# Routing, a routed feed-forward and its two neighbours interleaved in a four-layer block, and the gate spread of two feed-forwards in one matmul

### What is the reference?

```python
x = x + L1_xattn(layernorm(x), ctx, ctx, mask, bias)        # 16 heads of 8
# L1_ffn: 8 experts of 64, two chosen per token, one shared expert of 128
scores = sigmoid(xf @ gate_w.T + lb_bias)
topw, topi = top_k(scores, 2); topw = topw / (topw.sum(-1) + 1e-8)
for e in range(8):
    m = topi == e; sel = m.any(-1)
    wmean = (topw * m).sum() / max(m.sum(), 1)              # one mean gate per expert, over ALL tokens
    out += where(sel, mlp_e(xf) * wmean, 0)                 # silu(x@gw.T) * (x@uw.T) @ dw.T
x = x + out + mlp_shared(xf)
x = x + L2_xattn(layernorm(x), ctx, ctx)                    # retention with decay
x = x + L2_ffn(layernorm(x))                                # 16 experts of 64, gates per token, and a shared one
```

### What does the change do?

Attention 1, feed-forward 1 and retention are given hooks into each other. Inside attention 1 each finished batch gets its norm, two batches later in the loop its transposes, and on GpSimd its fp16 halves; the weights' halves are made on GpSimd too. The routing is a class with two parts, 12 tiles inside the last batch of attention and 4 tiles behind it. A new feed-forward 1 takes the shared expert of all chunks first, then the routed pairs; the spreading matrix is ones and zeros, in one fp16 pass, and the mean gates multiply the rows of the second weights (in place, 4 tiles of 128x128). After each chunk the next norm's statistics, scaling and the first two query rotations run on VectorE, and retention's keys on GpSimd. In feed-forward 2 the two fp16 passes of the spread become one matmul over 64 rows (high halves in rows 0 to 15, low in 32 to 47), with the unused rows set to zero. Retention's buffers are placed anew, and one semaphore increment of experts 0 moves to an earlier place.

```diff
-        def narrow_attention(layer, nm, late=(), ahead=None):
+        class Gate:
...
+            PARTS = ((0, 12), (12, TILES))
+            CHOSEN = 3
...
+            def choose(self, v, h):
...
+                c.settle()
+                c.step(v.tensor_copy(indexf[:, T, :], index[:, T, :]))
+                c.step(v.tensor_tensor(wsum[:, T], top8[:, T, 0], top8[:, T, 1], ALU.add)).settle()
...
+                c.step(v.tensor_tensor(C, slots, wide(indexf[:, T, 0]), ALU.is_equal))
+                c.step(v.tensor_tensor(Hh, slots, wide(indexf[:, T, 1]), ALU.is_equal)).settle()
+                c.step(v.tensor_tensor(G, C, wide(wk[:, T, 0]), ALU.mult))
+                c.step(v.tensor_tensor(Hw, Hh, wide(wk[:, T, 1]), ALU.mult)).settle()
+                c.step(v.tensor_tensor(G, G, Hw, ALU.add))
+                v.tensor_tensor(C, C, Hh, ALU.add).then_inc(g_ready, 1)
+                v.wait_ge(g_ready, self.base["ready"] + h + 1)
+                c.settle()
...
+        def narrow_attention(layer, nm, late=(), ahead=None, after=None, lead=None):
...
                 for b in range(B):
                     for k in range(QK):
                         split_(b, k)
+                    if after and b == 1:
+                        lead.weights(g)
+                    if after and b >= 2:
+                        after.power(g, b - 2, b - 1)
+                    if after and b >= 3:
+                        lead.halves(g, b - 3)
+                if after:
+                    lead.halves(g, B - 3)
+                    for b in (B - 2, B - 1):
+                        after.power(g, b, b + 1)
+                        lead.halves(g, b)
...
                 for u in range(B * PER_BATCH):
                     b, n = divmod(u, PER_BATCH)
                     weigh(u)
+                    if after and b >= 2 and n == 2:
+                        after.turn(pe, b - 2, b - 1, bank[TR])
+                    if after and b >= 2 and n == 3:
+                        pe.wait_ge(nrm_xt, after.ready(b - 2))
...
+                    if after and b == B - 1 and n == 3:
+                        pe.wait_ge(x_done, x0 + B - 2)
+                        lead.gate.logits(pe, 0, bank[PR])
...
                 for part in range(2):
                     mix(B * GROUPS - 1, part)
+                if after:
+                    after.turn(pe, B - 2, B - 1, bank[TR])
                 out(B - 1)
...
+                    if after and b >= 2 and n == 2:
+                        after.copy(act, b - 2, b - 1, bank[TR])
...
+                if after:
+                    lead.gate.exps(act, 0)
+                    after.copy(act, B - 2, B - 1, bank[TR])
...
+                    if after and b >= 2 and n == 1:
+                        after.scale(v, b - 2, b - 1)
...
+                    if after and b and n == 7:
+                        v.wait_ge(x_done, x0 + b)
+                        after.stats(v, b - 1, b)
+                    if after and b == B - 1 and n == 4:
+                        lead.gate.scores(v, 0, bank[PR])
+                if after:
+                    after.scale(v, B - 2, B - 1)
+                    lead.gate.top(v, 0)
                 norm_out(B - 1)
+                if after:
+                    lead.gate.places(v, 0, 8)
                 out(B - 1)
+                if after:
+                    v.wait_ge(x_done, x0 + B)
+                    after.stats(v, B - 1, B)
+                    lead.gate.places(v, 8, 12)
+                    after.scale(v, B - 1, B)
...
+        FeedLead = namedtuple("FeedLead", "gate weights halves programs")
+        def routed_feed_forward(layer, nm, after, ahead):
...
+            E, NT = E1, 5
...
+            LAG = 2
...
+            inners = [(c, routed) for c in range(CHUNKS)] + [(c, t) for c in range(CHUNKS) for t in range(routed)]
+            downs = [(c, t) for c in range(CHUNKS) for t in [routed] + list(range(routed))]
...
+                for w, to in ((wg, wg16), (wu, wu16)):
+                    flat = w.rearrange("p t c -> p (t c)")
+                    g.tensor_tensor(flat, flat, scale_col[:, 0:1].to_broadcast([P, NT * P]), ALU.mult).then_inc(s["w16"], 1)
+                    g.wait_ge(s["w16"], at + 1)
+                    g.tensor_copy(to[:, 0, :], flat).then_inc(s["w16"], 1)
+                    g.wait_ge(s["w16"], at + 2)
+                    g.tensor_tensor(to[:, 1, :], flat, to[:, 0, :], ALU.subtract).then_inc(s["w16"], 1)
+                    at += 3
...
+            def halves(g, k):
+                cols = slice(k * S, (k + 1) * S)
+                g.wait_ge(nrm_xt, nm.ready(k))
+                g.tensor_copy(x16[:, 0, cols], xn_t[:, cols]).then_inc(s["x16"], 1)
+                g.wait_ge(s["x16"], 2 * k + 1)
+                g.tensor_tensor(x16[:, 1, cols], xn_t[:, cols], x16[:, 0, cols], ALU.subtract).then_inc(s["x16"], 1)
...
+                def inner(m):
...
+                        pe.wait_ge(s["hidden"], m - 1)
+                    if t < routed:
+                        gate.ready(pe, c)
...
+                    for b0, w16 in ((0, wg16), (2, wu16)):
+                        for k, (w, xk) in enumerate(PASSES):
+                            last = pe.matmul(bank[b0 + m % 2][:, :], w16[:, w, t * P:(t + 1) * P], x16[:, xk, cols],
+                                             start=k == 0, stop=k == 2)
+                    if t < routed:
+                        last = pe.matmul(bank[SPREADS[m % 2]][:, :], spread16[0:E, t * P:(t + 1) * P],
+                                         gates16[0:E, cols], start=True, stop=True)
+                    last.then_inc(s["inner"], 1)
...
+                for m in range(2):
+                    inner(m)
+                pe.wait_ge(nrm_xt, nm.ready(B - 2))
+                nm.turn(pe, B - 1, B, bank[TURNED])
+                gate.logits(pe, 1, bank[LOGITS])
+                for k in range(CHUNKS - 1):
...
+                    gate.turn(pe, k, bank[SPREADS[k % 2]])
+                gate.total(pe, bank[TOTALS])
+                gate.ready(pe, 1)
+                gate.turn(pe, CHUNKS - 1, bank[SPREADS[(CHUNKS - 1) % 2]])
+                for m in range(2, CHUNKS):
+                    inner(m)
+                pe.wait_ge(s["spread"], 1)
+                for t in range(routed):
+                    last = pe.matmul(bank[TOTALS][:, 8 + t:9 + t], spread[0:E, t, :], wmean[0:E, 2:3], start=True, stop=True)
+                last.then_inc(s["spread"], 1)
+                d = 0
+                for m in range(CHUNKS, len(inners) + LAG):
+                    if m < len(inners):
+                        inner(m)
+                    while d < len(downs) and inner_no[downs[d]] <= m - LAG:
+                        down(d)
+                        d += 1
+            def scalar(act):
+                nm.copy(act, B - 1, B, bank[TURNED])
+                gate.exps(act, 1)
+                for k in range(CHUNKS):
+                    gate.turned(act, k)
+                    src = bank[SPREADS[k % 2]][0:E, :]
+                    cols = slice(k * CHUNK, (k + 1) * CHUNK)
+                    act.activation(gates16[0:E, cols], src, ACT.Copy).then_inc(g_t, 1)
...
+                def add(k):
+                    v.wait_ge(s["down"], (k + 1) * NT)
+                    xs = x[:, k * CT:(k + 1) * CT, :]
+                    v.tensor_tensor(xs, bank[DOWNS[k % 2]][:, :].rearrange("p (t d) -> p t d", d=D), xs, ALU.add)\
+                     .then_inc(x_done, 1)
+                    v.wait_ge(x_done, x0 + k + 1)
+                    after.stats(v, 2 * k, 2 * k + 2)
+                gate.choose(v, 0)
+                gate.scores(v, 1, bank[LOGITS])
+                gate.top(v, 1)
+                gate.places(v, 12, TILES)
+                gate.choose(v, 1)
+                gate.totals(v)
+                for m in range(2):
+                    hidden(m)
+                gate.mean(v, bank[TOTALS])
+                v.tensor_copy(wmean[0:E, 3:4], wmean[0:E, 2:3]).then_inc(s["spread"], 1)
+                for m in range(2, len(inners)):
+                    hidden(m)
+                    if m == CHUNKS - 1:
+                        v.wait_ge(s["spread"], 2)
+                        c.step(v.tensor_copy(row_mean[:, 0:routed], bank[TOTALS][:, 8:8 + routed])).settle()
+                        for t in range(routed):
+                            last = v.tensor_scalar(wd[:, t, :], wd[:, t, :], row_mean[:, t:t + 1], None, ALU.mult)
+                        last.then_inc(s["spread"], 1)
+                    k = (m - CHUNKS - LAG - 1) // routed - 1
+                    if (m - CHUNKS - LAG - 1) % routed == 0 and k >= 0:
+                        add(k)
+                    if (m - CHUNKS - LAG - 1) % routed == 2 and k >= 0:
+                        after.scale(v, 2 * k, 2 * k + 2)
+                        ahead["rotate"](v, k)
+                after.scale(v, B - 4, B - 2)
+                ahead["rotate"](v, CHUNKS - 2)
+                add(CHUNKS - 1)
```

(100 more changed lines are left out.)

176 lines of the change are left out of this document (added).

### Where does the old version spend its time?

The page is one execution under the profiler, slowest core; times in us unless marked ns, Lnnn a source line. Parts: engine busy times, 40 slices in busy tenths (PEclk is TensorE's granted clock), DMA queues, the critical chain, the costliest instruction groups (busy, mean ns, idle before and its releaser), DMA issues.

```text
span 1593.5 us, 37007 instructions
## 1 busy us (share of the span) xinstructions
PE 1389.0 (87%) x14394; PEld 853.0 (54%) x14394; DVE 1006.3 (63%) x2452; ACT 887.8 (56%) x1456; POOL 774.9 (49%) x703
## 2 busy tenths in 40 slices
PE   5999999987899999998899898485776987999948
PEld 3666666655677777776344343243553553444425
DVE  5877777795634444447688888645664334666653
ACT  4877777765689999997444443121332223555512
POOL 5877777774579999897423231202301004334200
PEclk9999999998899999999799999698787996999968
DMA  8000000000112100010010110000000000000000
GB/s 260 8 8 2 8 8 8 2 15 28 31 32 90 56 26 26 26 47 28 4 60 31 38 50 1 1 0 27 2 3 1 1 7 4 8 8 5 1 1 27
DMA packets 26078, 39.53 MB, mean 25 GB/s; under 512 B 7060, under 2 KB 13112, under 8 KB 25432
## 3 DMA queue, kind: packets, MB, share of 16 engines
q1 hardware_dynamic: 25368, 35.58, 7.0%
q0 software_dynamic: 576, 2.10, 0.7%
HBM read 38.72 MB, written 1.05 MB: 25 GB/s over the span
## 4 chain that ended last, share of the span: by engine, by line
PE 67%; DVE 22%; issue 4%; ACT 4%; POOL 2%; DMA 1%; SPq 0%; POOLq 0%; DVEq 0%; ACTq 0%
PE bank L1660 10%; PE bank L1601 9%; PE bank L1927 5%; PE bank L681 5%; DVE sbuf L810 4%; PE bank L1913 4%; PE bank L1100 3%; PE bank L619 3%; DVE sbuf L827 2%; PE bank L1169 2%; PE bank L635 2%; DVE sbuf L332 2%; PE bank L1150 2%; PE bank L1120 2%; PE bank L1917 2%
## 5 line engine op out<-in xcount | busy, mean ns | idle before, releaser
L1611 ACT ACTIVATE sbuf<-bank,sbuf 128x512 f32<-128x512 f32 (+1 forms) x512 | 323.0, 684 | 36.7 <-PE bank L1601 24.7
L1631 POOL TENSOR_TENSOR sbuf<-sbuf 128x512 f16<-128x512 f32 x256 | 304.3, 1196 | 61.1 <-ACT sbuf L1611 59.9
L1660 PEld LDWEIGHTS bank<-sbuf 128*128 128x128 f16 x3072 | 194.9, 99 | 73.5 <-issue 14.5
L1660 PE MATMUL bank<-sbuf 128*128 128x128 f16 x3072 | 215.4, 220 | 12.4 <-DVEq L1748 6.3
L1601 PE MATMUL bank<-sbuf 128*128 128x512 f16 x768 | 209.1, 382 | 0.1
L810 DVE TENSOR_REDUCE sbuf<-bank 128x4 f32<-128x1024 f32 x128 | 156.2, 1221 | 75.6 <-PE bank L635 62.7
L312 POOL TENSOR_TENSOR sbuf<-sbuf 128x4 f32<-128x4 f32 (+2 forms) x21 | 28.3, 1349 | 348.1 <-DVE sbuf L307 348.1
L1063 POOL TENSOR_TENSOR sbuf<-sbuf 128x512 f16<-128x512 f32 x128 | 148.1, 1178 | 70.3 <-ACT sbuf L1279 70.2
L588 POOL TENSOR_TENSOR sbuf<-sbuf 128x512 f16<-128x512 f32 x64 | 66.6, 1040 | 234.9 <-ACT sbuf L740 234.9
L1743 DVE SCALAR_TENSOR_TENSOR sbuf<-bank,sbuf 128x128 f32<-128x128 f32 x256 | 71.7, 342 | 171.1 <-PE bank L1660 164.1
L681 PE MATMUL bank<-sbuf 128*32 128x256 f32 x2048 | 138.4, 389 | 1.6 <-ACT sbuf L760 1.6
(11 more groups left out here) (254 smaller groups left out, 2674.2 us busy)
## 6 DMA issues: line engine op xcount, KB each, us to landing
sbuf<-w SPq DMA_DIRECT2D x32, 256.0 KB, 2.9
sbuf<-bias_t SPq DMA_DIRECT2D x4, 1024.0 KB, 12.8
sbuf<-ctx_t SPq DMA_DIRECT2D x24, 128.0 KB, 3.5
sbuf<-bias_q POOLq DMA_DIRECT2D x4, 512.0 KB, 10.5
sbuf<-mask_t SPq DMA_DIRECT2D x8, 256.0 KB, 2.8
sbuf<-bias_t SPq DMA_DIRECT2D x8, 256.0 KB, 3.1
sbuf<-mask_q SPq DMA_DIRECT2D x8, 256.0 KB, 3.6
sbuf<-bias_q SPq DMA_DIRECT2D x8, 256.0 KB, 3.9
```

The costliest lines, as they stand in the source:

```text
L1611: last = act.activation(to, bank[u % 4][:, :], ACT.Gelu, bias=b1[u // U][:, u % FT0:u % FT0 + 1], scale=1 / SCALE)
L1631: g.tensor_tensor(hid16[1][:, u % BUFS, :], hid[:, u % 4, :], hid16[0][:, u % BUFS, :], ALU.subtract)\
L1660: last = pe.matmul(bank[4 + out_no % 2][:, j * P:(j + 1) * P], hid16[h][:, u % BUFS, j * P:(j + 1) * P], w2_16[p][:, w, f * D:(f + 1) * D] ...
```

### How fast was the old version?

| | before |
|---|---|
| median of 3 runs | 1600.39 us (1596.59 to 1604.29) |
| the profiled execution: its time | 1595.35 us |
| its span, first to last instruction | 1593.5 us |
| mean granted TensorE clock, of full speed | 0.933 |
| busy share: TensorE, VectorE, ScalarE, GpSimd | 87%, 63%, 56%, 49% |
| chain that ended last: TensorE, VectorE | 67%, 22% |

### What happened to the run time?

Faster: a run takes 2.9% less time than it did.

The changed kernel takes 1554.52 us (median of 4 runs, 1554.30 to 1554.77) against 1600.27 us before: the ratio is 0.9714, 95% interval 0.9690 to 0.9737. The profiled execution took 1554.71 us, its span is 1552.9 us. The two spans differ by 40.6 us, the medians by 45.75; the profiled execution of before, at 1595.35 us, was itself shorter than its other runs.

What follows compares the result with a forecast made beforehand. Three stretches bound the time: the norm and routing ahead of feed-forward 1, its TensorE-bound loop, and the norm and rotation behind. 1600 - 37 there + 8 for attention 1 - 7 for feed-forward 2 = 1564 us, range 1551 to 1579.

Steps and rivals of the forecast that it cites:

- Start and loop of feed-forward 1: From attention 1's end to feed-forward 1's loop, 15 us instead of 34; the loop itself gains 3 us net.
- VectorE's extra work makes hidden tiles late: In feed-forward 1's loop, VectorE also carries norm and rotation, so late hidden tiles give back some 3 us.
- The stretch behind it: Next norm and first rotation, behind feed-forward 1's loop: only last chunk's norm and one rotation stay, 8 us instead of 23.
- Feed-forward 2 gives 7 us: In TensorE-bound feed-forward 2, half of 0.53 us saved in 32 units, 7 us after a little for longer setup.
- Attention 1 pays 8 us: In attention 1, 1.6 us VectorE and 0.4 us TensorE work added a batch cost 8 us over some seven batches.
- The slow case, 1606 us: Added norms stall attention 4 us a batch (30 us), VectorE bursts stop feed-forward's loop (16 us): 1606 us; chance slower 0.02.

### Why the prediction came near, and what missed

The forecast was 1564 us, 36 us less than before; 1554.5 us were measured, 45.7 less. The main cause of the measured gain is the joints, the stretches between two sublayers: VectorE's norms, routing and rotations moved from stretches in which TensorE waited into stretches in which it works. Undone singly, the two joints cost 11.5 and 15.3 us. With norm and routing put back behind attention 1 the kernel took 1566.0 us, with norm and rotations put back behind feed-forward 1 it took 1569.8, both with the same matmuls. Putting back only the second spread pass of feed-forward 2 gave 1564.0. With all three put back it took 1590.2 us beside 1555.7 for the changed kernel and 1602.8 for the one before: 34.5 us are theirs, and 12.6 us belong to the rest of the change, feed-forward 1 itself above all (one spread pass, the shared expert first, the weights' halves made early, gates on rows). The traces of the two show 5.1 of these 12.6 us, between attention 1 and retention's first mask; how the 12.6 divide was not tried.

Point by point:

- *Start and loop of feed-forward 1: 34 us become 15, and the loop 3 us shorter.* From the end of attention 1 to the last matmul of the second weights it was 92.6 us before and is 71.7, where the forecast gives 71. The sum held, the split did not: a start 9 us longer than forecast met a loop 8 us shorter than forecast, which is in part luck. TensorE's routed work starts 24.1 us after attention, not 15, since VectorE's last norm and routing take 13.6 us, then the last transposes, a copy and a table load of 1.28 us follow, and two more shared units run, in a stretch with a granted clock of 0.67. The loop in turn is shorter: four shared units are done ahead instead of two, and nothing was given back to late tiles (next point). About 3 of the 13.6 us came with GpSimd, which the change lets clear retention's buffers and rotate its keys just then; with that work put behind the loop, together with norm and rotations, the same VectorE part took 10.7 us. The lines show one scaling of 128x32, first beside GpSimd's clearing in the changed kernel, then without it:

```profile
1019.04 1.95 POOL L2481 MEMSET sbuf<- 128x1088 f32 x2
1019.25 1.77 DVE L534 TENSOR_SCALAR sbuf<-sbuf 128x32 f32<-128x32 f32 x1
...
1017.67 0.18 DVE L534 TENSOR_SCALAR sbuf<-sbuf 128x32 f32<-128x32 f32 x1
```

- *VectorE's extra work makes hidden tiles late and gives back some 3 us.* It does not: VectorE is busy for 34.17 of 47.60 us, and TensorE stands for 0.19. With the norm taken out of the loop TensorE stood for 0.15.
- *The stretch behind it falls from 23 to 8 us, a gain of 15.* From the last matmul of the second weights to retention's first mask it fell from 26.9 us to 11.3, a gain of 15.6. This step held. Undone, it costs 15.3 us, net of the 3 us that feed-forward 1's start then gets back.
- *Feed-forward 2 gives 7 us.* From the end of retention to attention 3 it fell by 8.1 us, in a second trace of the changed kernel by 6.3. A unit fell by 0.21 us rather than half of 0.53, which is 6.7 us in 32 units, and the way from the norm's start to the first matmul grew from 34.2 to 35.3 us by the longer setup. Most of the rest lies in the loop's start: from the first unit to the fifth it took 12.1 us before and 9.7 now, and the granted clock, 0.50 at first in both, was back at 1.00 some 9 us after the first matmul before and some 5 now.
- *Not in the sum:* retention itself got 2.4 us shorter (54.95 to 52.55; 53.84 in the second trace). With norm, rotations and keys put back behind feed-forward 1 it took 55.93.
- *The base.* The traces account for 40.6 us, the medians for 45.7. The kernel before spread from 1596.6 to 1610.8 us over all its timed runs, the changed one from 1553.9 to 1556.4, and the one profiled execution of before lay below them all. Which stretch of it varies from run to run no trace here shows, so that some 5 us of the measured gain stay unexplained.
- *Attention 1 pays 8 us, about 1.1 us a batch, since VectorE and TensorE are both nearly full.* This step failed, and in its mechanism more than in its sum. Attention pays 4.3 to 5.5 us. In the steady batches the added VectorE work, 25.85 to 26.92 us in 30, costs 0.17 us a batch, for it goes into VectorE's waits for TensorE, which fall from 3.78 to 2.74 us a batch; with the same work done twice the waits fell only to 2.09, and the second dose cost 0.88 us a batch, near the forecast's price. The rest, 3.5 to 4.7 us, lies in the last two batches, where the routing of 12 tiles runs: its 24 matmuls hold TensorE for 2.9 us at a granted clock of 1.00, and for 3.4 where the clock fell. How much of the rest is theirs was not tried.
- *The slow case, 1606 us.* Its own terms, 30 us in place of 8 and 16 more, give 1602. Neither came.

The routing's matmuls in the timeline of the changed kernel; then two stretches of its last batches (the clock is the third number from the right), in which the clock fell; then the same stretches in the kernel with the norm put back behind feed-forward 1, where the same code kept the clock:

```profile
989.74 3.36 PE L517 MATMUL bank<-sbuf 128*128 128x8 f32 x24
```

```profile
990.00:995.00 5.00, 4.67 (x39) 3.48 (x41) 2.83 (x3) 1.06 (x1) 0.00 (x0) 0.69 0.00 0
995.00:1000.00 5.00, 5.00 (x44) 1.99 (x44) 3.43 (x7) 2.21 (x3) 0.00 (x0) 0.63 0.02 3
```

```profile
990.00:995.00 5.00, 4.41 (x51) 2.82 (x51) 3.74 (x5) 2.11 (x2) 0.00 (x0) 1.00 0.01 3
995.00:1000.00 5.00, 4.39 (x48) 2.35 (x48) 2.97 (x7) 1.44 (x2) 0.00 (x0) 1.00 0.00 0
```

Another account, that fewer matmuls and a higher granted clock (mean 0.933 before, 0.947 after) carry the gain, falls: putting a joint back changes no matmul, so by it each would have cost less than 5 us, and they cost 15.3 and 11.5 us.

### What carries over to other kernels?

Read a joint between stages as a stretch of its own: one engine works there and the matmul engine stands, for over 20 us behind feed-forward 1. Doing that work tile by tile inside the neighbouring stage was worth 15.3 us here, and 11.5 at the other joint. An engine busy for 86% of a stage still had room for one more microsecond a batch at a sixth of its price, and little room for a second one, so price added work by the waits it can fill, and look apart at the last batch, where matmuls of the next stage stand in the same queue. Count the chain behind the last batch step by step, table loads and the slow first matmuls with it: what is moved shortens the stretch, but what must come last stays, and work moved to an idle third engine can slow it, as GpSimd's did here by 3 us.

### What did the hardware show that I had not expected?

- The scaling of 16 tiles on VectorE takes 9.70 us while GpSimd clears buffers and rotates keys (in the kernel with the norm put back behind feed-forward 1), and 4.19 us in the changed kernel's norm ahead of feed-forward 2, with GpSimd idle. That is 0.61 and 0.26 us a tile. The Trainium skill, GPSIMD Engine Reference, § 1. Specifications, says that GpSimd shares its SBUF interfaces with VectorE, in contention with some of VectorE's forms; the two times here agree with it. The hidden tiles' multiplications, which read PSUM, kept their 0.69 us beside GpSimd. The two scalings, and the multiplications' groups in the loop of the changed kernel:

```profile
1088.72 9.70 DVE L333 TENSOR_SCALAR sbuf<-sbuf 128x128 f32<-128x128 f32 x16 [3.08 <-POOL sbuf L313]
...
1156.95 4.19 DVE L333 TENSOR_SCALAR sbuf<-sbuf 128x128 f32<-128x128 f32 x16 [3.08 <-POOL sbuf L313]
...
L2130 DVE SCALAR_TENSOR_TENSOR sbuf<-bank,sbuf 128x512 f32<-128x512 f32 x17 | 11.7, 690 | 13.9 <-ACT sbuf L2119 13.9
L2133 DVE TENSOR_TENSOR sbuf<-sbuf,bank 128x512 f32<-128x512 f32 x16 | 11.0, 686 | 0.5
```

- A spread matmul over 64 rows costs what one over 16 rows costs: 400 ns each in feed-forward 2, here the group of the changed kernel, and 400 ns for the 64 of 16 rows before. The Trainium skill, TensorE: Matmul & The Clock Gate, § Why this matters for your kernels, says that a single matmul over 32 rows takes the same time as one over 128; the two means, over 16 and 64 rows, agree with such a rule.

```profile
L2307 PE MATMUL bank<-sbuf 64*128 x32 | 12.8, 400 | 0.0
```

- Retention's first 32 score matmuls took either 2.04 us, at a granted clock of 0.50, or 1.15 us, at 1.00. In the three kernels in which TensorE had stood for over 20 us ahead of them (the one before, the one with the norm put back behind feed-forward 1, the one with all three put back) they took 2.04 or 2.05. In the changed kernel, with a gap of 2.29 us, they took 1.15, and in its repeat, after the same gap, 2.04. So a long stand was not needed for the lower clock, and what decided it is not shown here. The changed kernel, then its repeat:

```profile
1088.00 1.15 PE L2508 MATMUL bank<-sbuf 32*64 32x256 f32 x32 [2.29 <-ACT sbuf L2586]
...
1085.41 2.04 PE L2508 MATMUL bank<-sbuf 32*64 32x256 f32 x32 [2.29 <-ACT sbuf L2586]
```

- During its 24 routing matmuls, with TensorE busy, the granted clock of the changed kernel fell from 1.00 to 0.50 for some 7 us within attention. It stayed at 1.00 in three other executions of the same code: the changed kernel's repeat, and the kernels with the norm put back behind feed-forward 1 and with two spread passes. What decides it is not shown here; attention took 1.2 us longer with the fall.
